# A two-layer decoder on one core: the shared expert's work put inside the routed experts' stage, and the first stage's weights handled in pieces

## The chip, the core and the metric

The kernel runs on one core of one Trainium2 chip. The metric is the device time of one execution in microseconds. The engines are TensorE (PE in the profile, PEld for its weight loads), VectorE (DVE), ScalarE (ACT), GpSimd (POOL) and SyncE (SP, which here only issues DMAs).

## The reference, cut to what matters

The model has 16 sequences of 128 tokens (2048 tokens) of width 512 and two layers. Layer 0 is a quantised Mamba block, a cross attention and a mixture of experts; layer 1 is two attentions and a feed-forward block. Two places matter. The first is the weight quantisation of the Mamba block, once per weight:

```python
def qw(w):
    s = jnp.max(jnp.abs(w)) / 127.0
    return (jnp.clip(jnp.round(w / s), -128.0, 127.0), s)
```

The second is the mixture of experts, with one shared expert that sees all tokens and seven routed ones that see at most 292 tokens each:

```python
def _ffn(x, w1, w2):
    h = x @ w1
    x1, x2 = jnp.split(h, 2, axis=-1)
    return x1 * jax.nn.silu(x2) @ w2
shared_sum = jax.vmap(_ffn, in_axes=(None, 0, 0))(flat_x, shared_w1, shared_w2).sum(0)
...
kept = jnp.take_along_axis(mask.T, sel_idx, axis=1)
w = jnp.where(kept, jnp.take_along_axis(aff.T, sel_idx, axis=1), 0.0)
inp = flat_x[sel_idx]
out = jax.vmap(_ffn)(inp, routed_w1, routed_w2)
routed_sum = jnp.zeros_like(flat_x).at[sel_idx].add(out * w[:, :, None])
return (shared_sum + routed_sum).reshape(B, S, D)
```

## The kernel before, in words

The residual stream X stays in SBUF as 16 tiles of 128 tokens. The stages run one after the other, each an own block of five engine programs, and all engines meet between blocks; inside a block the order on each engine is the order of the code, and semaphores tie the engines together. Products in the experts are made of bf16 high and low parts: a float32 value is split into `h` (a rounded copy) and `l` (the rest), and `split_matmul` (L1088) issues three matmuls, high by high (L1093), high by low (L1094) and low by high (L1095).

**First stage** (`stage_weights`, L205). SyncE loads five weights whole, in the order input projection (4 MB), convolution, x projection, dt projection, output projection (2 MB), and then the first half of x (L234 to L243). VectorE takes the absolute maximum of each weight (L277), GpSimd reduces over partitions (L270), VectorE computes scales and writes int8 (L289), ScalarE widens to bf16 (L257). The next stage (`stage_mamba`) begins with VectorE's row statistics of x (L176 in `ln_stats_dve`), the normalisation and quantising (L358), transposes, and the input products (L435). These wait for all eight diagonal matrices that GpSimd makes (L387). SyncE meanwhile stores the bf16 input projection to memory (L343).

**Routing** (`stage_route`, L1214). After a normalisation stage, ranks and a threshold search decide which tokens each expert keeps. The search is a loop of ten turns on VectorE with one small matmul in each (L1318 to L1333). SyncE stores the kept counts and token weights at the end. GpSimd only makes small matrices there, and ScalarE one sigmoid (L1269).

**Routed experts** (`stage_routed`, L1400). Seven experts go through a pipeline, with a lag for each step. VectorE finds the token rows of expert e by three comparing passes over 2048 counts (`index`, L1529). GpSimd gathers them from memory by indirect DMA (L1464). TensorE transposes them (L1578), ScalarE and VectorE split them (L1499, L1540), TensorE makes the hidden products (L1589), ScalarE and VectorE the gate and its split (L1505, L1551, L1512, L1557), TensorE the output (L1600), VectorE scales by the token weight (L1565), and GpSimd adds the rows to `sums` in memory by indirect DMA (L1475). A scatter waits until the one before has landed; the rows' buffer holds two experts, so VectorE's scaling of expert e waits for the scatter of expert e - 2.
The weights have two float32 slots and three bf16 slots. SyncE loads expert e when expert e - 2 is split (L1441); ScalarE makes the high part (`w_high`, L1493), GpSimd the low part (`low`, L1469). The shared expert counts here as expert 7: its weights are loaded and split at the end of this stage. On GpSimd the order in turn j is gather(j), low(j - 1), scatter(j - 4), and so low(7) stands in turn 8 ahead of scatter(4).

**Shared expert** (`stage_shared`, L1607). Four units of 512 tokens, each with 48 hidden matmuls and 24 output matmuls on TensorE. SyncE loads the routed sums of the unit's tokens (L1628), VectorE adds these to X (L1670), then the unit's own output (L1677).

## Time and profile before

| what | value |
|---|---|
| median of 3 runs | 3669.27 us (3668.11 to 3669.38) |
| the profiled execution | 3671.89 us |
| its span, first to last instruction | 3670.2 us |
| TensorE busy | 3061.2 us, 83% |
| VectorE busy | 2735.8 us, 75% |
| GpSimd busy | 1782.8 us, 49% |
| ScalarE busy | 1619.7 us, 44% |
| mean granted TensorE clock | 0.914 of full speed |

The span is divided by stages, and a stage is bounded by what it waits for, not by the share of busy time over the whole. The view by stretches of time gives, for each stretch, the busy time of each engine, the granted clock and the load of the DMAs. The timeline gives single instructions with their start, their duration and, in brackets, how long the engine had been idle before and who ended that. A long idle time with a releaser on the engine that should be busy is what one looks for.

### The profile page before, as it was taken

What the parts mean: (1) busy time and instruction counts of PE and PEld (TensorE: products, weight loads), DVE (VectorE), ACT (ScalarE), POOL (GpSimd) and SP (SyncE); (2) the same over time, 40 slices, a digit from 0 to 9 for tenths busy, and PEclk for the clock granted to TensorE, in tenths of its full rate; (3) what the DMA queues carried; (4) which work ended last, traced back from release to release, by engine and by line L of the source; (5) the groups of instructions that cost most, each with busy time, mean ns of one, the idle gap of its engine ahead of it and who ended that gap; (6) DMA issues with size and microseconds to landing.
All of it is one profiled execution on the core that took longest, in us unless ns stands there. A gap on an engine that the chain in (4) does not pass through costs nothing. (4 is left out here: it accounts for less than half of the span.)

```text
span 3670.2 us, 63549 instructions
## 1 busy us (share of the span) xinstructions
PE 3061.2 (83%) x17220; PEld 1867.8 (51%) x17434; DVE 2735.8 (75%) x4844; ACT 1619.7 (44%) x2919; POOL 1782.8 (49%) x1229
## 2 busy tenths in 40 slices
PE   2479976599989825568999996977999999969998
PEld 1268853488756623235666663543555555534444
DVE  5679975799877567268888884875888888884555
ACT  3677745777544312114545452433545455432111
POOL 1289961799711006424424241324878888741221
PEclk9689987799999857788999998988999999979999
DMA  3100011000010225312232322332111111110001
GB/s 129 46 1 1 0 46 47 1 1 0 23 49 20 98 91 178 79 68 65 48 86 46 86 46 63 84 63 62 35 36 36 34 34 37 29 38 26 26 26 46
DMA packets 283002, 177.15 MB, mean 48 GB/s; under 512 B 235774, under 2 KB 245486, under 8 KB 280082
## 3 DMA queue, kind: packets, MB, share of 16 engines
q1 hardware_dynamic: 277362, 167.30, 16.3%
q0 software_dynamic: 3920, 8.44, 1.2%
q8 instruction: 49, 0.80, 0.1%
q14 instruction: 55, 0.45, 0.0%
q10 hardware_dynamic: 1616, 0.16, 0.0%
HBM read 100.67 MB, written 20.64 MB: 33 GB/s over the span
## 5 line engine op out<-in xcount | busy, mean ns | idle before, releaser
L740 DVE TENSOR_TENSOR_SCAN X<-wq_in,pair 128x1024 f32<-128x1024 f32 x256 | 562.4, 2265 | 50.6 <-ACT wq_in L705 24.6
L782 POOL TENSOR_TENSOR X<-X,cbc 128x1024 f32<-128x1024 f32 x256 | 540.0, 2138 | 23.7 <-DVE X L740 20.8
L1093 PE MATMUL pair<-arena 128*128 (+2 forms) x1666 | 480.6, 308 | 56.7 <-DMA arena<-arena 46.3
L1094 PE MATMUL pair<-arena 128*128 (+2 forms) x1725 | 503.0, 310 | 6.6 <-DMA arena<-arena 3.3
L1095 PE MATMUL pair<-arena 128*128 (+2 forms) x1727 | 500.2, 310 | 0.2
L834 PE MATMUL pair<-X,ident_f 128*128 128x256 f32 x2048 | 487.7, 381 | 14.4 <-POOL X L782 14.4
L834 PEld LDWEIGHTS pair<-X,ident_f 128*128 128x128 f32 x2048 | 372.0, 191 | 65.1 <-POOL X L782 19.9
L705 ACT ACTIVATE wq_in<-dt,A 128x508 f32 (+1 forms) x512 | 325.2, 707 | 132.7 <-DVE X L740 132.5
L1971 POOL TENSOR_TENSOR arena<-arena 128x320 f32<-128x320 f32 x128 | 126.0, 1005 | 343.7 <-ACT arena L1996 343.7
L2513 POOL TENSOR_TENSOR arena<-arena 128x512 f32<-128x512 f32 x192 | 243.8, 1271 | 87.6 <-DVE arena L2543 87.5
L1094 PE MATMUL pair<-arena,zh 128*128 (+2 forms) x765 | 264.1, 345 | 3.3 <-issue 0.2
L1095 PE MATMUL pair<-arena,zl 128*128 (+2 forms) x768 | 265.1, 345 | 0.2
L1093 PEld LDWEIGHTS pair<-arena 128*128 128x128 bf16 (+1 forms) x1728 | 169.9, 98 | 178.5 <-issue 42.7
L2543 DVE TENSOR_TENSOR arena<-pair,arena 128x512 f32<-128x512 f32 x384 | 251.1, 683 | 7.1 <-POOL arena L2519 2.3
L2519 POOL TENSOR_TENSOR arena<-arena 128x512 bf16<-128x512 f32 x192 | 220.2, 1160 | 49.9 <-ACT arena L2483 49.7
L1093 PE MATMUL pair<-arena,zh 128*128 (+2 forms) x708 | 242.2, 342 | 2.0 <-PEq L1117 1.8
L1095 PEld LDWEIGHTS pair<-arena 128*128 128x128 bf16 (+1 forms) x1728 | 170.3, 99 | 115.8 <-issue 4.3
L1094 PEld LDWEIGHTS pair<-arena 128*128 128x128 bf16 (+1 forms) x1728 | 170.1, 98 | 106.5 <-issue 3.3
L2552 DVE SCALAR_TENSOR_TENSOR X<-pair,arena,X 128x512 f32 (+1 forms) x256 | 189.5, 743 | 1.0 <-PE pair L1095 1.0
L823 PE MATMUL pair<-b_diag,dtuT 128*128 128x256 bf16 x1024 | 156.8, 277 | 13.8 <-DVE X L740 11.4
L1976 POOL TENSOR_TENSOR arena<-arena,minus_half 128x5 f32<-128x5 f32 x64 | 78.0, 1218 | 167.1 <-DVE arena L2109 167.1
L2483 ACT ACTIVATE arena<-arena 128x512 bf16<-128x512 f32 x192 | 120.4, 627 | 80.7 <-POOL arena L2513 80.5
(393 smaller groups left out, 6748.4 us busy)
## 6 DMA issues: line engine op xcount, KB each, us to landing
arena<-in_w_qkv SPq DMA_DIRECT2D x4, 2560.0 KB, 9.1
ff_wf<-in_ff_w SPq DMA_DIRECT2D x11, 768.0 KB, 4.2
cbc<-c_rows SPq DMA_DIRECT2D x8, 1024.0 KB, 7.3
ex_wf<-in_ex_w SPq DMA_DIRECT2D x8, 1024.0 KB, 5.9
arena<-in_w_latent SPq DMA_DIRECT2D x16, 512.0 KB, 3.5
ex_kept<-kept_counts SPq DMA_DIRECT2D x7, 1024.0 KB, 9.3
arena<-arena SPq DMA_TRANSPOSE x384, 2.5
expert_sums<-moe_zeros SPq DMA_DIRECT2D x1, 4864.0 KB, 15.1
```

Source lines behind the costliest of these rows:

```text
L705: ins = act.activation(out[:, :, n, 1:], src[:, :, 1:], ACT.Exp, scale=col(at(c.A, i), nq * SN + n))
L740: dve.tensor_tensor_scan(hst[:, k % RING, :], a, PR[k % 2][:], 0.0, ALU.mult, ALU.add).then_inc(h_ready, 1)
L782: g.tensor_tensor(hst[:, k % RING, :], hst[:, k % RING, :], cbc[:, nq, b0 * SN * P:(b0 + 2) * SN * P], ALU.mult).then_inc(hc_ready, 1)
L823: ins = pe.matmul(out[:, :, hh * HP:(hh + 1) * HP], dtuT[:, s, (b0 + b) * 2 + hh, :], bdiag[:, b0 + b, hh, nq * SN:(nq + 1) * SN, :], star ...
L834: ins = pe.matmul(out, c.ident_f[:], src[:, :, n, :], start=False, stop=(nq == NST // SN - 1 and p == 1 and n == SN - 1))
L1093: pe.matmul(out, lh, rh, start=start, stop=False)
L1094: pe.matmul(out, lh, rl, start=False, stop=False)
L1095: return pe.matmul(out, ll, rh, start=False, stop=stop)
L2513: g.tensor_tensor(A[:, n, :], A[:, n, :], B[:, n, :], ALU.add).then_inc(y_ready, 1)
L2519: g.tensor_tensor(yl[:, s * NQC + n, :], A[:, n, :], yh[:, s * NQC + n, :], ALU.subtract).then_inc(yl_ready, 1)
L2543: ins = dve.tensor_tensor(rows(buf[:, chunk, :]), src, repeated(tab[:, which, chunk, :], 4), ALU.mult)
L2552: dve.scalar_tensor_tensor(xt, b_out[j % 2], at(rsum, i % 4)[:, j:j + 1], xt, ALU.mult, ALU.add).then_inc(x_done, 1)
```

## The change

It has four parts.

- **First stage.** The input projection is loaded in four pieces and the output projection in two, in the order input, output, x, dt, convolution. The absolute maxima are taken piece by piece and joined by two small reductions. The input projection is quantised and widened in four pieces. The row statistics of the first half of x are made at the end of VectorE's program here, and the Mamba stage's first half leaves them out.
- **Routing.** The shared expert's weights are loaded here to their own buffers, ScalarE makes the high part and GpSimd the low part.
- **One stage for all experts.** `stage_shared` is gone. Units 0 and 1 are computed by TensorE at the head, ahead of the first routed transposes, and units 2 and 3 at the end; the hidden products of unit 2 stand around the last routed output. Units 0 and 1 use the routed experts' y buffer as scratch, units 2 and 3 the buffer of kept counts; within each pair both units have the same places, so a unit's high part waits for the output of the one before.
- **The sums.** After the last scatter SyncE loads all four units' routed sums into the place of the float32 weights (three slots, so the fourth load waits for the first addition), and VectorE adds them to X after all shared outputs. The split of expert 7 on ScalarE and GpSimd is gone from the routed pipeline.

The core of the diff:

```diff
+    if not stats_made:
+        with dve.Fori(0, tiles) as t:
+            dve.bn_stats(st[:, bass.ds(t, 1), :].rearrange("p a b -> p (a b)"),
+                         x(t)).then_inc(step.sem, 1)
+        step.n += tiles
...
+                for k in range(KD):
+                    sp.dma_start(in_part(w_in, k), d["w_in"][k * P:(k + 1) * P]).then_inc(ld_in[k], 16)
+                rows = CD * P // 2
+                for k in range(2):
+                    sp.dma_start(out_part(w_out, k).rearrange("p (k n) -> p k n", n=D),
+                                 d["w_mout"][k * rows:(k + 1) * rows].rearrange("(k p) n -> p k n", p=P)).then_inc(ld_out[k], 16)
+                sp.dma_start(w_xp[:].rearrange("p (k n) -> p k n", n=XP),
+                             d["w_xp"].rearrange("(k p) n -> p k n", p=P)).then_inc(ld_w[1], 16)
+                sp.dma_start(w_dt[:], d["w_dt"]).then_inc(ld_w[2], 16)
+                sp.dma_start(w_cv[:].rearrange("p (k n) -> p k n", n=TAPS),
+                             d["w_conv"].rearrange("(k p) n -> p k n", p=P)).then_inc(ld_w[0], 16)
...
+                for k in range(KD):
+                    act.wait_ge(q8_ok, k + 1)
+                    act.activation(in_part(outs[0], k), in_part(q8[0], k), ACT.Copy).then_inc(wb_ok, 1)
+                for i in range(1, 5):
+                    act.wait_ge(q8_ok, KD + i)
                     act.activation(outs[i], q8[i][:], ACT.Copy).then_inc(wb_ok, 1)
...
+                for k in range(KD):
+                    dve.wait_ge(ld_in[k], 16)
+                    dve.tensor_reduce(am_in[:, k:k + 1], in_part(w_in, k), AX.X, ALU.max,
+                                      apply_absolute_value=True).then_inc(parts_ok, 1)
+                for k in range(2):
+                    dve.wait_ge(ld_out[k], 16)
+                    dve.tensor_reduce(am_out[:, k:k + 1], out_part(w_out, k), AX.X, ALU.max,
+                                      apply_absolute_value=True).then_inc(parts_ok, 1)
+                dve.wait_ge(parts_ok, KD + 2)
+                dve.tensor_reduce(am[:, 0:1], am_in[:], AX.X, ALU.max).then_inc(am_ok, 1)
+                dve.tensor_reduce(am[:, 4:5], am_out[:], AX.X, ALU.max).then_inc(am_ok, 1)
+                for i in (2, 3, 1):
+                    dve.wait_ge(ld_w[i - 1], 16)
+                    dve.tensor_reduce(am[:, i:i + 1], ws[i][:], AX.X, ALU.max,
                                       apply_absolute_value=True).then_inc(am_ok, 1)
                 for i in range(5):
                     step(dve.memset(c.mcoef[:, i:i + 1], unit[i]))
...
+                for k in range(KD):
+                    dve.tensor_scalar(in_part(q8[0], k), in_part(w_in, k), inv[:, 0:1], None, ALU.mult).then_inc(q8_ok, 1)
+                for i in range(1, 5):
+                    dve.tensor_scalar(q8[i][:], ws[i][:], inv[:, i:i + 1], None, ALU.mult).then_inc(q8_ok, 1)
+                dve.wait_ge(ld_x, 16)
+                for t in range(HT):
+                    dve.bn_stats(c.st[:, t, :], c.X[:, t, :]).then_inc(stats_ok, 1)
...
+            sp.dma_start(swf[:, 0:N1].rearrange("p (k n) -> p k n", k=KD),
+                         d["ex_w1"][ER].rearrange("(k p) n -> p k n", p=P)).then_inc(sw_in, 16)
+            sp.dma_start(swf[:, N1:].rearrange("p (k n) -> p k n", k=FE // P),
+                         d["ex_w2"][ER].rearrange("(k p) n -> p k n", p=P)).then_inc(sw_in, 16)
...
+            act.wait_ge(sw_in, 32)
+            act.activation(swh, swf[:], ACT.Copy).then_inc(swh_ready, 1)
...
+            g.wait_ge(swh_ready, 1)
+            g.tensor_tensor(swl, swf[:], swh, ALU.subtract).then_inc(swl_ready, 1)
...
+        def home(i):
+            return flat(y[:]) if i < EARLY_UNITS else flat(kc[:])
...
-            load(ER, ER % 2)
+            sp.wait_ge(wl_ready, ER)
+            sp.wait_ge(scat, ER * NR * 16)
+            for i in range(NB):
+                wait(sp, sx_done, i - 2)
+                sp.dma_start(s_sums(i).rearrange("p (t n) -> p t n", t=4),
+                             d["sums"][i * 512:(i + 1) * 512].rearrange("(t p) n -> p t n", p=P)).then_inc(r_in[i], 16)
...
-                if 1 <= j <= ER + 1:
+                if 1 <= j <= ER:
...
-            w_high(ER, ER % 2)
...
+            def shared_high(i, m):
+                act.wait_ge(sgf_ready, i * 2 + m + 1)
+                wait(act, sy_ps, i * 4)
+                act.activation(s_gh(i, m), s_g(i, m), ACT.Copy).then_inc(sgh_ready, 1)
...
+            for j in range(1, ER + 3):
+                if j <= ER:
+                    w_high(j - 1, (j - 1) % 2)
+                if j == 1:
+                    shared_hidden(0)
+                if j == 2:
+                    for i in range(1, EARLY_UNITS):
+                        shared_hidden(i)
...
+            def routed_add(i):
+                dve.wait_ge(r_in[i], 16)
+                dve.wait_ge(sy_done, (i + 1) * 4)
+                xt = flat(c.X[:])[:, i * 4 * D:(i + 1) * 4 * D]
+                dve.tensor_tensor(xt, xt, s_sums(i), ALU.add).then_inc(sx_done, 1)
...
+                if j == 0:
+                    shared_gate(0)
+                if j == 1:
+                    for i in range(1, EARLY_UNITS):
+                        shared_gate(i)
+                        shared_add(i - 1)
+                    shared_add(EARLY_UNITS - 1)
...
+            tail = list(range(EARLY_UNITS, NB))
+            for i in tail[:1]:
+                shared_mul(i, 0)
+                shared_low(i, 0)
+            scale(ER - 1, (ER - 1) % 2)
+            for i in tail[:1]:
+                shared_mul(i, 1)
+                shared_low(i, 1)
+            for i in tail[1:]:
+                shared_gate(i)
+                shared_add(i - 1)
+            for i in tail[-1:]:
+                shared_add(i)
+            for i in range(NB):
+                routed_add(i)
...
+                if e == 0:
+                    pe.wait_ge(sy_done, EARLY_UNITS * 4)
...
+            for i in range(EARLY_UNITS):
+                shared_hidden(i)
+                if i > 0:
+                    shared_output(i - 1)
+            shared_output(EARLY_UNITS - 1)
+            for j in range(2, ER + 3):
+                if j >= 4:
+                    output(j - 4, j % 2)
+                if j < ER + 2:
+                    transpose(j - 2, j % 2)
+                if j >= 3:
+                    hidden(j - 3, (j - 3) % 2)
+            tail = list(range(EARLY_UNITS, NB))
+            for i in tail[:1]:
+                shared_hidden(i, (2, 0))
+            output(ER - 1, (ER - 1) % 2)
+            for i in tail[:1]:
+                shared_hidden(i, (3, 1))
+            for i in tail[1:]:
+                shared_hidden(i)
+                shared_output(i - 1)
+            for i in tail[-1:]:
+                shared_output(i)
...
```

## Rows read from the trace of the kernel before

**Rows 1.** Busy time by stage: stretch, length, engines (instructions), clock, DMA

```profile
0.00:49.80 49.80, 0.00 (x0) 0.00 (x0) 25.46 (x26) 14.35 (x7) 1.57 (x11) 1.00 0.56 196
...
1355.60:1552.00 196.40, 97.50 (x539) 59.40 (x546) 101.27 (x135) 43.92 (x58) 101.15 (x50) 0.74 0.50 145
...
1552.00:1618.80 66.80, 64.11 (x282) 28.49 (x288) 29.37 (x36) 9.37 (x17) 0.01 (x1) 0.97 0.18 63
...
1618.80:3670.00 2051.20, 1869.59 (x10853) 1016.94 (x11028) 1575.30 (x3564) 815.43 (x1803) 966.45 (x813) 0.95 0.20 49
```

**Rows 2.** Timeline of the routed stage's head: start us, us, engine, line, what

```profile
1361.37 2.35 DVE L1529 TENSOR_SCALAR_CACHE_REDUCE ex_compared<-ex_kept,ex_slots 128x2048 f32<-128x2048 f32 x1 [4.48 <-DMA ex_kept<-kept_counts]
...
1365.35 2.76 ACT L1493 ACTIVATE moe_wh<-ex_wf 128x3072 bf16<-128x3072 f32 x1 [63.75 <-DMA ex_wf<-in_ex_w]
...
1380.29 6.04 POOL L1469 TENSOR_TENSOR moe_wl<-ex_wf,moe_wh 128x3072 bf16<-128x3072 f32 x1
...
1394.23 2.76 ACT L1493 ACTIVATE moe_wh<-ex_wf 128x3072 bf16<-128x3072 f32 x1 [14.78 <-DMA ex_wf<-in_ex_w]
...
1398.83 0.42 PE L1093 MATMUL pair<-ex_zh,moe_wh 128*128 128x292 bf16 x1
```

**Rows 3.** Timeline of the routed stage's end and the shared stage's first product

```profile
1515.89 0.38 PE L1094 MATMUL pair<-moe_wl,ex_gh 128*128 128x512 bf16 x1 [1.76 <-DVE ex_gl L1557]
...
1517.84 5.99 POOL L1469 TENSOR_TENSOR moe_wl<-ex_wf,moe_wh 128x3072 bf16<-128x3072 f32 x1 [24.85 <-ACT moe_wh L1493]
...
1532.62 0.61 PE L1093 MATMUL pair<-moe_wh,ex_gh 128*36 128x512 bf16 x1 [14.20 <-DVE ex_y L1565]
...
1552.12 0.58 PE L1093 MATMUL pair<-zh,moe_wh 128*128 128x512 bf16 x1 [16.75 <-PEq L1411]
```

**Rows 4.** Timeline of the first stage and the start of the next

```profile
14.37 0.44 SPq L242 DMA_DIRECT2D w_out_f<-in_w_mout  x1
...
14.78 8.69 DVE L277 TENSOR_REDUCE absmax<-w_in_f 128x1 f32<-128x8192 f32 x1 [14.78 <-DMA w_in_f<-in_w_in]
...
25.99 4.41 DVE L277 TENSOR_REDUCE absmax<-w_out_f 128x1 f32<-128x4096 f32 x1
...
31.46 4.49 DVE L289 TENSOR_SCALAR w_q<-w_in_f,w_inv_scale 128x8192 int8<-128x8192 f32 x1
...
35.98 7.03 ACT L257 ACTIVATE wq_in<-w_q 128x8192 bf16<-128x8192 int8 x1 [19.54 <-DVE w_q L289]
...
50.20 4.84 DVE L176 BATCH_NORM_STATS2 ln_stats<-X  x8 [0.18 <-issue]
...
56.78 9.21 POOL L387 TENSOR_TENSOR conv_diag<-ident_b,wq_cv 128x512 bf16<-128x512 bf16 x8 [25.84 <-SPq L325]
...
69.37 3.60 PE L435 MATMUL pair<-xqT,wq_in 128*128 128x512 bf16 x8 [0.52 <-DVE xqT L364]
```

**Rows 5.** DMA issues, 0 to 60 us: count, KB each, us from issue to landing

```profile
w_out_f<-in_w_mout SPq DMA_DIRECT2D x1, 2048.0 KB, 10.3
```

**Rows 6.** Timelines at 537, 1300, 1312 and 1430 us

```profile
537.50 0.83 DVE L185 TENSOR_TENSOR ln_var<-ln_stats 128x8 f32<-128x8 f32 x1
...
1300.01 1.28 ACT L1269 ACT_TABLE_LOAD   x1 [2.65 <-PEq L1117]
...
1311.94 0.17 DVE L1325 TENSOR_SCALAR bits<-bits 112x7 int32<-112x7 int32 x1
...
1430.19 6.03 POOL L1469 TENSOR_TENSOR moe_wl<-ex_wf,moe_wh 128x3072 bf16<-128x3072 f32 x1
...
1433.08 3.18 DVE L1544 COPY ex_weight<-ex_tokens 128x3 f32<-128x3 f32 x1
```

**Rows 7.** Timeline of the shared stage's end; landing of the four L1628 loads

```profile
1608.17 2.29 DVE L1670 TENSOR_TENSOR X<-X,sh_sums 128x2048 f32<-128x2048 f32 x1
...
1616.58 0.69 DVE L1677 TENSOR_TENSOR X<-pair,X 128x512 f32<-128x512 f32 x1 [0.60 <-PE pair L1095]
...
DMA to landing us min/median/max: 5.1/5.2/8.1
```

More of the change, by code:

```diff
@@ L208, in stage_weights @@
     nc = c.nc
-    ld_w = [c.sem(f"mw_{n}_loaded") for n in ("in", "conv", "x", "dt", "out")]
+    ld_in = [c.sem(f"mw_in{k}_loaded") for k in range(KD)]
+    ld_out = [c.sem(f"mw_out{k}_loaded") for k in range(2)]
+    ld_w = [c.sem(f"mw_{n}_loaded") for n in ("conv", "x", "dt")]
+    parts_ok, stats_ok = c.sem("absmax_parts_ready"), c.sem("row_stats_ready")
     ld_s, ld_x = c.sem("mw_small_loaded"), c.sem("x_loaded")
@@ L1211, in _, with stage_route @@
             staggered(pe, NT, [(0, transpose)] + ([(1, logits)] if gate else []) + beside_t(pe), peel=NT if beside else 2)
-def stage_route(c, d, lg, zeros_out):
+def stage_route(c, d, lg, zeros_out, swh, swl):
     nc = c.nc
@@ L1566, in scale, with shared_mul @@
                                       at(wcol, e)[0:n, r:r + 1], None, ALU.mult).then_inc(y_ready, 1)
-            staggered(dve, ER, [(4, scale), (2, weights), (2, z_low), (0, index), (3, mul(0)), (3, mul(1)), (3, low(0)),
-                                (3, low(1))])
+            def shared_mul(i, m):
+                dve.wait_ge(sh1_ps, i * 2 + m + 1)
+                dve.wait_ge(ssl_ready, i * 2 + m + 1)
+                wait(dve, sgl_ready, i * 2 + m - 1)
+                dve.tensor_tensor(s_g(i, m), bank(c, m), s_silu(i, m), ALU.mult).then_inc(sgf_ready, 1)
@@ new lines, in shared_low, with shared_gate, shared_add @@
+            def shared_low(i, m):
+                dve.wait_ge(sgh_ready, i * 2 + m + 1)
+                dve.tensor_tensor(s_gl(i, m), s_g(i, m), s_gh(i, m), ALU.subtract).then_inc(sgl_ready, 1)
+            def shared_gate(i):
+                for m in range(2):
+                    shared_mul(i, m)
+                for m in range(2):
+                    shared_low(i, m)
+            def shared_add(i):
+                for j in range(4):
+                    dve.wait_ge(sy_ps, i * 4 + j + 1)
+                    xt = at(c.X, i * 4 + j)
+                    dve.tensor_tensor(xt, bank(c, 4 + j), xt, ALU.add).then_inc(sy_done, 1)
@@ new lines, in routed_add @@
+            def routed_add(i):
[3 more added lines that the diff above has]
+                dve.tensor_tensor(xt, xt, s_sums(i), ALU.add).then_inc(sx_done, 1)
+            for j in range(ER + 3):
+                if j >= 4:
+                    scale(j - 4, j % 2)
+                if 2 <= j < ER + 2:
+                    weights(j - 2, j % 2)
+                    z_low(j - 2, j % 2)
+                if j < ER:
+                    index(j, j % 2)
+                if j == 0:
[5 more added lines that the diff above has]
+                    shared_add(EARLY_UNITS - 1)
+                if j >= 3:
+                    for f in (mul(0), mul(1), low(0), low(1)):
+                        f(j - 3, (j - 3) % 2)
@@ L1571, in _, with shared_hidden @@
         @block.tensor
         def _(pe):
+            sw1, sw2 = shared_weights()
+            def shared_hidden(i, parts=(2, 0, 3, 1)):
+                for m in parts:
+                    if i == EARLY_UNITS:
+                        pe.wait_ge(sl_ready if m >= 2 else gf_ready, (ER - 1) * 2 + m % 2 + 1)
+                    wait(pe, ssl_ready if m >= 2 else sgf_ready, (i - 1) * 2 + m % 2 + 1)
+                    for k in range(KD):
+                        ins = split_matmul(pe, bank(c, m), (sw1(swh, k, m), sw1(swl, k, m)),
+                                           (zh[:, k, i * 512:(i + 1) * 512], zl[:, k, i * 512:(i + 1) * 512]), k == 0, k == KD - 1)
+                    ins.then_inc(sh2_ps if m >= 2 else sh1_ps, 1)
@@ new lines, in shared_output @@
+            def shared_output(i):
+                pe.wait_ge(sgl_ready, (i + 1) * 2)
+                if i == EARLY_UNITS:
+                    pe.wait_ge(zl_ready, ER * NR)
+                    pe.wait_ge(y_ready, ER * NR)
+                for j in range(4):
+                    wait(pe, sy_done, (i - 1) * 4 + j + 1)
+                    for k in range(FE // P):
+                        ins = split_matmul(pe, bank(c, 4 + j),
+                                           (s_gh(i, k)[:, j * P:(j + 1) * P], s_gl(i, k)[:, j * P:(j + 1) * P]),
+                                           (sw2(swh, k), sw2(swl, k)), k == 0, k == FE // P - 1)
+                    ins.then_inc(sy_ps, 1)
@@ L1710, in stage_moe @@
         zh, zl = c.zh, c.zl
+        swh, swl = (c.sb(n, [P, N], BF16, ctx=keep) for n in ("shared_wh", "shared_wl"))
         with ExitStack() as early:
```

173 lines of the change are left out of this document (64 added, 109 removed).

## The prediction

> **What bounds the kernel now.** I read the stretches by stage first [rows 1]. Three of them are touched. The first stage (0 to 49.8 us) has no TensorE work: VectorE is busy 25.5 us and the DMAs half the time. The routed stage (1355.6 to 1552.0) keeps TensorE busy for only 97.5 of 196.4 us. The shared stage behind it (66.8 us) is the opposite: TensorE is busy 64.1 us, nearly all of it. So the change moves a TensorE-bound piece into a piece where TensorE waits. The question is how much of its cost fits into the waits, and what the piece pushes back when it is put ahead of the routed work.
>
> The timelines say where those waits are. At the head [rows 2] the first routed hidden product runs at 1398.8, 43 us into the stage. Two chains lead there: VectorE's token index (three passes of 2.35 us for each expert), and the weight slots (GpSimd's low part of expert 0 from 1380.3 to 1386.3, the next load behind it, ScalarE's high part at 1394.2). At the end [rows 3] GpSimd does the shared expert's low part at 1517.8, after waiting 24.9 us for it, and the scatters of experts 4, 5 and 6 stand behind it in its queue. TensorE waits 14.2 us at 1532.6 for one of these, and 16.8 us more before the shared stage begins at 1552.1.
>
> **The first stage.** Now VectorE starts its absolute maxima when all of the 4 MB weight has landed (14.8) and the last one ends at 30.4 [rows 4]. With the weight in four parts and the output weight in two, each maximum runs under the next part's transfer. The bound becomes the landing of all weights. The order of the loads changes, their bytes don't, and x stays last, so I take the landing of the last one now: issued at 14.4 plus 10.3 [rows 4, 5] is 24.7. The three small maxima take 25.99 - 23.47 = 2.5 us together (between the end of the first and the start of the last [rows 4]) and are now last; about 1.5 us of them stands behind the last landing. They end at 26.2 instead of 30.4: 4.2 us. The quantised weight then goes to ScalarE in four parts. ScalarE now starts at 36.0, 4.5 us behind VectorE's start at 31.5; it will start 1.2 us behind, and three more instructions cost it some 0.6 us: 2.7 us more. VectorE gets the eight row statistics (4.8 us [rows 4]) into this stage. Its quantising of 8.3 us (31.5 to 39.8) and these end near 41, and with the 1.2 us of small steps behind them near 42, level with ScalarE; that costs about 0.3. The stage ends 6.6 us earlier.
>
> Removing the statistics from the next stage would give 4.8, but GpSimd's eight diagonals start only at 56.8 and last 9.2, to 66.0, while TensorE's first product is at 69.4 and needs them [rows 4]. GpSimd waited for nothing that the code shows; the profile names SyncE, whose store of the weight is then landing. If this start stays tied to the stage's begin, the product moves to 66.1: 3.3 us, not 4.8. First stage and its follower: **-9.9 us**, bounds -7 and -12.
>
> **Routing.** Its DMAs of 1.5 MB land under VectorE's rank work, and ScalarE, which has only its sigmoid there, makes the high part (2.76 us, the same form as [rows 2]). GpSimd's subtraction of 128x3072 takes 6.0 us and is new here; it should start near 1310.6: the stage begins at 1300.0 [rows 6], the load takes 7.7 (as from 1386.5, just behind GpSimd's low part, to 1394.2 in [rows 2]), the high part 2.8. GpSimd itself has spare time. But [rows 6] show what else it does: while the same subtraction runs from 1430.19 to 1436.22, VectorE's copy of 128x3, begun at 1433.08, ends at 1436.26, with it; and VectorE's 128x8 subtraction or addition, 0.17 us elsewhere, took 0.83 beside GpSimd's tensor work at 537.5. The three index passes, with one SBUF input and an accumulator, run at full speed beside the low part at 1380.3 [rows 2]. In the threshold search, the small tensor_scalar at 1311.94 [rows 6] is thus held until 1316.7. The search is one serial chain, so the stage loses about 4.2 us. Bounds: 0 (none held) and 6.0 (a whole subtraction). I take **+4.2**.
> The Trainium skill, page "SBUF — State Buffer", section "Who interferes with whom", states this as a rule: copies, tensor_scalar without an accumulator and two-SBUF-input operations on VectorE contend with GpSimd for a shared port pair, which the first one keeps for its whole instruction. By that rule the trace's held copy and its unheld index passes both agree, and the loss is between 3.6 and 6 us; without it this term would be 0.
>
> **The head of the merged stage.** I count from the present times (routing's 4.2 left out). TensorE can begin unit 0 at 1355.8 and finish its hidden products near 1368. But ScalarE first waits for expert 0's weights, 1365.35, and 2.76 us of copy [rows 2], and VectorE first does index 0 (three passes from 1361.37 and small steps, 7.5 us, to 1368.9). Activation at 1369.4 after a table load of 1.28 [rows 6], then product, high and low at 0.6 to 0.7 us each (a 128x512 VectorE operation is 0.69 [rows 7]): unit 0's gate ends at 1372.9, 4.0 us during which index 1 waits. Index 1 ends at 1380.4, not 1376.5. TensorE does unit 1's hidden (48 products of 0.216 us: 64.1 us for 288 loads [rows 1], less a cold start) by 1380.5 and unit 0's output (24) by 1385.7. Unit 1's high part waits for that, as both units share their buffers; its low part, two SBUF inputs, then meets GpSimd's low part of expert 0, now 1384.4 to 1390.4, and is held like [rows 6]. Low ends at 1391.8, VectorE adds unit 0, TensorE's output of unit 1 starts at 1392.6 after 6.9 us of idling. After 14.2 and 16.8 us of waiting the products took 0.61 and 0.58, after 1.8 only 0.38 [rows 3]; I add 1.7 us for some ten slow ones. Transposes start at 1400.4; 3.7 us for these and their split; index 2 takes 7.5, to 1411.6; the split of expert 1 and the first routed hidden product come at 1413.1, against 1398.8: 14.3 us. Then expert 3's load: its slot frees 6 us after gather 2, at 1421.5, and with 6.8 us to land it makes ScalarE some 1.2 us late. Head: **+15.5 us**. The nearest rows give the bounds: without the held low part 3.9 less, without the late load 1.2 less, so 10.4; with the slow clock through unit 1 (48 more products at 0.2 us extra) 25.
>
> The turns between are unchanged: the same order on every engine, and GpSimd's low 1 ends before gather 3 is due.
>
> **The tail.** TensorE ends the last routed hidden product at 1514.1 (1515.89 - 1.76 [rows 3]). GpSimd no longer waits for a low part at 1517.8, so scatters 4 and 5 go out when their rows are ready, and the 14.2 us wait goes. From 1514.1 TensorE has 24 + 18 + 24 + 48 + 24 + 24 = 162 products, 35.0 us at 0.216. To that: 0.5 us for the third routed tile; and unit 3's high part waits for unit 2's last output (shared buffers again), so 3.0 us of gate and 2.1 of slow products: 1554.7, and the last addition 1555.5. The routed sums are now added behind all shared ones: three of 2.29 us [rows 7] end at 1562.4; the fourth load must wait for the first of them (1557.9) and lands 5.2 later [rows 7] at 1563.2, so the last ends at 1565.5. VectorE's last operation of this kind now ends at 1617.3 [rows 7]. Tail: **-51.8 us**, bounds -45 (another 7 us of gaps as at the head) and -56 (no gap before unit 3's output, the load hidden). The scatters land by 1533 and the loads of sums by 1542, hidden under TensorE; uncovered they would cost up to 8.
>
> **Sum.** -9.9 + 4.2 + 15.5 - 51.8 = -42.0 us. The profiled execution took 3671.9 us (span 3670.2), 2.6 above the median of 3669.3, so a term of it is as good as one of the median: 3669.3 - 42.0 = 3627.3.
>
> **The rivals.**
> First, GpSimd holds nobody up in routing and at the head: -4.2 and -3.9, 3619. For it: most VectorE work in both places is of the kind that isn't held. Against: [rows 6].
> Second, the head is dearer: the index chain is late by more, as unit 1 runs at the slow clock or each gate waits once more, at 23.5 us instead of 15.5: 3635. For it: three engines hand over in turn there, and the routed stage's mean clock was 0.74 [rows 1]. Against: unit 0's 48 products run without a pause.
> Third, the first stage doesn't do what is said of it: its parts land together near 14.8, since they share the queue's engines, and the diagonals hold the products back entirely: 3.0 us is left of 9.9: 3634. Against: the loads now land in the order of their issue.
> Fourth, slower than before: TensorE, now busier through these stages, gets a lower granted clock in the 2051 us behind them, where it is busy for 1870 us at 0.95 [rows 1]. It decides from a clock lower by (42 + 7) / 1870 = 2.6%; 0.92 would give 3684 or so. Against it: the dense shared stage had 0.97 and the routed one with its gaps 0.74, so in this kernel the clock falls with waiting.
>
> **How the numbers follow.** Forecast 3627.3: 0.50. First rival 0.18, second 0.17, third 0.11, fourth 0.04 (half of it over the bound). About 0.2%, 7 us, is what a measurement of this kernel can tell from no change. The forecast's own range is 3620 to 3634; to hold the first three rivals it becomes 3615 to 3640. All but the fourth and 0.01 of the second's far end are faster: faster 0.95, same 0.03, slower 0.02.
>
> **What would show it.** In the changed profile: the first product of the Mamba stage near 59.5 instead of 69.4; one VectorE tensor_scalar of over 4 us in the search; unit 1's low part 3 to 4 us long beside GpSimd's subtraction; the merged stage some 227 us long, against 263 for the two; no wait of TensorE over 3 us after the last expert; four 2.29 us additions as its last VectorE work. A head shift above 20 us, or a TensorE wait in the tail on a scatter, would prove me wrong.

## The result and the profile after

The changed kernel takes **3626.33 us** (median of 4 runs, 3624.26 to 3630.01) against 3669.32 us for the kernel before on the same chip (4 runs): a ratio of 0.9882, 95% interval 0.9864 to 0.9899, 43.0 us less. The forecast was 3627.3 us in a range of 3615 to 3640. The execution profiled here took 3624.26 us, with a span of 3622.5 us and a mean granted clock of 0.921.

The busy time by stretch answers to [rows 1]. The columns are as there; the stretches are the first stage, Mamba to gating, routing, the merged stage, and everything behind it.

```profile
0.00:42.80 42.80, 0.00 (x0) 0.00 (x0) 31.51 (x43) 14.63 (x10) 1.57 (x11) 1.00 0.65 228
42.80:1288.80 1246.00, 1022.33 (x5518) 757.40 (x5544) 963.64 (x852) 734.84 (x1034) 708.93 (x351) 0.89 0.08 27
1288.80:1349.90 61.10, 7.94 (x28) 6.20 (x28) 41.25 (x223) 4.33 (x3) 10.33 (x6) 0.50 0.09 28
1349.90:1574.60 224.70, 161.15 (x821) 86.84 (x834) 135.59 (x171) 50.36 (x73) 94.94 (x49) 0.87 0.47 139
1574.60:3622.50 2047.90, 1862.90 (x10853) 1015.26 (x11028) 1575.30 (x3564) 814.73 (x1803) 966.34 (x813) 0.95 0.20 49
```

One stage of 224.7 us has taken the place of two of 263.2 (196.4 + 66.8, [rows 1]), with the same 161 us of TensorE work in it. Routing costs 5.5 us of that: it was 55.6 us long (1300.0 in [rows 6] to 1355.6). The last stretch holds the same work as before and isn't touched. It took 2051.2 us before, 2047.9 here, and between 2047.4 and 2053.7 in the experiments' profiles, so those 3.3 us belong to the run and not to the change. They are the larger part of what the spans (47.7 us apart) differ more than the medians (43.0).

Timeline of the first stage and the next one's start, for [rows 4]:

```profile
6.68 2.29 DVE L291 TENSOR_REDUCE absmax_in<-w_in_f 128x1 f32<-128x2048 f32 x1 [6.68 <-DMA w_in_f<-in_w_in]
...
20.86 2.29 DVE L295 TENSOR_REDUCE absmax_out<-w_out_f 128x1 f32<-128x2048 f32 x1 [0.92 <-DMA w_out_f<-in_w_mout]
...
25.84 0.18 DVE L302 TENSOR_REDUCE absmax<-w_cv_f 128x1 f32<-128x32 f32 x1
...
27.07 4.88 DVE L313 TENSOR_SCALAR w_q<-w_in_f,w_inv_scale 128x2048 int8<-128x2048 f32 x4
...
49.73 8.78 POOL L416 TENSOR_TENSOR conv_diag<-ident_b,wq_cv 128x512 bf16<-128x512 bf16 x8 [23.17 <-issue]
...
58.65 3.57 PE L464 MATMUL pair<-xqT,wq_in 128*128 128x512 bf16 x8 [2.70 <-POOL conv_diag L416]
```

The maxima follow the landings one by one (each after the first waits under 1 us for its piece) and end at 26.0. What deserves a look is GpSimd: as before it starts 6.9 us into the Mamba stage, and the profile now puts that down to "issue" and no longer to SyncE.

Timeline of routing, for [rows 6], and of the merged stage's head, for [rows 2]:

```profile
1298.25 5.99 POOL L1330 TENSOR_TENSOR shared_wl<-shared_wf,shared_wh 128x3072 bf16<-128x3072 f32 x1 [3.55 <-ACT shared_wh L1307]
...
1298.65 5.60 DVE L1360 TENSOR_TENSOR candidates<-threshold,bits 112x7 int32<-112x7 int32 x1 [0.27 <-DVE bits L1355]
...
1360.00 2.77 ACT L1580 ACTIVATE moe_wh<-ex_wf 128x3072 bf16<-128x3072 f32 x1 [61.84 <-DMA ex_wf<-in_ex_w]
...
1378.70 6.00 POOL L1556 TENSOR_TENSOR moe_wl<-ex_wf,moe_wh 128x3072 bf16<-128x3072 f32 x1
...
1381.20 4.66 DVE L1701 TENSOR_TENSOR ex_y<-ex_y 128x512 bf16<-128x512 f32 x2 [5.02 <-ACT ex_y L1612]
...
1386.61 0.59 PE L1122 MATMUL pair<-shared_wh,ex_y 128*128 128x512 bf16 x1 [6.17 <-DVE X L1713]
...
1395.35 1.07 PE L1789 MATMUL pair<-ident_f,ex_tokens 128*128 128x128 f32 x8 [0.88 <-DVE X L1713]
...
1407.23 0.42 PE L1122 MATMUL pair<-ex_zh,moe_wh 128*128 128x292 bf16 x1
```

In both places a VectorE subtraction or addition of two SBUF operands begins beside GpSimd's 6 us subtraction and is held until that ends. In the search the addition ends at 1304.25 and GpSimd at 1304.24. At the head GpSimd ends at 1384.70 and the first of unit 1's two low parts at 1385.26, about the length of one such operation later; it took 4.06 us by itself (the other 0.68). An addition of seven numbers in each partition takes 5.60 us. TensorE then idles 6.17 us and makes its next twelve products at 0.59 to 0.64 us instead of 0.38.

Timeline of the merged stage's end, for [rows 3] and [rows 7]; its first line is the last routed hidden product:

```profile
1523.42 0.29 PE L1124 MATMUL pair<-ex_zh,moe_wl 128*128 128x292 bf16 x1
...
1534.71 1.59 POOL L1562 DMA_INDIRECT expert_sums<-ex_y,ex_index  x1 [10.38 <-DVE ex_y L1690]
...
1554.78 1.29 DVE L1701 TENSOR_TENSOR ex_kept<-ex_kept 128x512 bf16<-128x512 f32 x2 [5.21 <-ACT ex_kept L1612]
...
1556.82 0.38 PE L1122 MATMUL pair<-shared_wh,ex_kept 128*128 128x512 bf16 x1 [2.80 <-DVE X L1713]
...
1562.81 6.68 DVE L1719 TENSOR_TENSOR X<-X,ex_wf 128x2048 f32<-128x2048 f32 x3
1570.43 2.29 DVE L1719 TENSOR_TENSOR X<-X,ex_wf 128x2048 f32<-128x2048 f32 x1 [0.94 <-DMA ex_wf<-expert_sums]
```

The waits of 14.2 and 16.8 us of [rows 3] are gone. The longest wait of TensorE behind the last expert is 2.80 us, and the products after it run at once at full speed. Four additions of the routed sums stand last.

### The profile page after: what moved, and what is told of

Its sections match the earlier page's. It is cut to its first block and busy times, and to the rows that moved or that the text cites. A ratio compares the mean times of both kernels' runs of the same rounds, so it can differ in the third digit from the quotient of the medians.

```text
span 3622.5 us, 63529 instructions
## 1 busy us (share of the span) xinstructions
PE 3054.3 (84%) x17220; PEld 1865.7 (52%) x17434; DVE 2747.3 (76%) x4853; ACT 1618.9 (45%) x2922; POOL 1782.1 (49%) x1229
## 6 DMA issues: line engine op xcount, KB each, us to landing
expert_sums<-moe_zeros SPq DMA_DIRECT2D x1, 4864.0 KB, 14.7
```

## The experiments

### The parts add up

The kernel before with the first stage's part of the diff alone, and with the rest of it alone.

```diff
 # run 1: only the first stage
-                for i, (w, src) in enumerate(((w_in, ...
+                for k in range(KD):
+                    sp.dma_start(in_part(w_in, k), d["w_in"][k * P:(k + 1) * P]).then_inc(ld_in[k], 16)
...
 # run 2: only routing and the merged stage
-        stage_routed(c, d, wh, wl)
-        stage_shared(c, d, zh, zl, wh, wl)
+        stage_experts(c, d, wh, wl, zh, zl, swh, swl)
```

> The kernel before with the first part of the change alone (weights in pieces, their order, the early row statistics); all stages from routing on are those of before. Theory (the parts are independent and add up): the first product of the Mamba stage at 58.7 us as with the whole change, 10.7 earlier than before; routing begins at 1288.8; the median is 3669 - 11 = 3658, the experts' two stages are 263 us long as before. Rival (part of this gain is given back later, or comes from elsewhere in the whole change): the first product is early but routing begins at 1292 or later, and the median is above 3662.

> The kernel before with the routing and merged-stage parts of the change alone; the first stage is that of before. Theory (they add up): routing 61.1 us long instead of 55.7, merged stage 224.7 instead of 263.2, sum -33.0, median 3636. Rival (what stages behind the experts gained in the profile of the whole change, 3.5 us in the 2051 us that are left, belongs to the change): the stretch behind is 2048 here too, and 2051 only in the kernel with the first stage alone. If instead it varies from run to run without regard to the change, it falls anywhere between 2047 and 2053 in all of these kernels.

Measured: 3659.43 us (9 runs; ratio 0.997, 0.996 to 0.998), which is 10.4 us less than before, and 3634.78 us (4 runs; ratio 0.9907, 0.989 to 0.9923), 35.1 less. Together 45.5, beside 43.0 for the whole, whose interval runs from 37 to 50 us. The first part's gain is all in the stretch that it touches: the first product comes at 58.28 instead of 69.37, and routing begins at 1288.3 instead of 1300.0. In the stages that they touch the parts do the same alone as together: routing is 61.2 us long in run 2 and the merged stage 224.2, against 61.1 and 224.7 in the changed kernel.

### Who holds VectorE in the search

One part moves the low part to VectorE, the other leaves it on GpSimd in twelve instructions.

```diff
 # run 3
-            g.tensor_tensor(swl, swf[:], swh, ALU.subtract).then_inc(swl_ready, 1)
...
+            dve.tensor_tensor(swl, swf[:], swh, ALU.subtract).then_inc(swl_ready, 1)
 # run 9
-            g.tensor_tensor(swl, swf[:], swh, ALU.subtract).then_inc(swl_ready, 1)
+            for q in range(0, N1 + N2, 256):
+                g.tensor_tensor(swl[:, q:q + 256], swf[:, q:q + 256], swh[:, q:q + 256], ALU.subtract).then_inc(swl_ready, 1)
```

> The changed kernel, with the shared weights' low part subtracted by VectorE, just before the threshold search, and not by GpSimd beside it. Theory (the 5.6 us operation in the search was held by GpSimd's subtraction): all ten operations that make the candidates take 0.17 us again; a 128x3072 subtraction on VectorE costs an estimate of 3.3 us (six times its 128x512 ones, pipelined) on the serial chain; routing is 55.7 + 3.3 = 59.0 us long instead of 61.1. Rival (that operation was slow for a reason of its own, such as waiting for its input): it still takes 5 us, and routing is 61 + 3.3 = 64 us.

> The changed kernel with one edit: GpSimd's subtraction of the shared expert's low part while routing, 128x3072, is made in 12 instructions of 256 columns. Theory (a VectorE operation of the contending kind is held until the GpSimd instruction that runs ends, not until the whole work ends): no VectorE operation of the search takes over 0.7 us, but several are held by up to 0.5 us one after another, the routing stage lies between 58.6 (subtraction on VectorE) and 61.1 (one piece), near 59. Rival (the hold lasts as long as GpSimd has work of this kind, or each later operation is held for a whole piece): one operation of 5 us again, or the stage as long as with one piece, 61 us.

The kernels of this section and the next three were run once each. The changed kernel's own four runs spread over 5.8 us, so a smaller difference of totals says little here, and the lengths of the stages carry the argument.

Timeline of run 3, VectorE:

```profile
1297.33 3.36 DVE L1355 TENSOR_TENSOR shared_wl<-shared_wf,shared_wh 128x3072 bf16<-128x3072 f32 x1
...
1300.60 0.16 DVE L1360 TENSOR_TENSOR candidates<-threshold,bits 112x7 int32<-112x7 int32 x1
```

Timeline of the run in pieces, GpSimd and VectorE:

```profile
1295.92 7.56 POOL L1331 TENSOR_TENSOR shared_wl<-shared_wf,shared_wh 128x256 bf16<-128x256 f32 x12 [3.41 <-ACT shared_wh L1307]
...
1296.47 0.17 DVE L1361 TENSOR_TENSOR candidates<-threshold,bits 112x7 int32<-112x7 int32 x1 [0.27 <-DVE bits L1356]
...
1298.55 0.57 DVE L1366 TENSOR_SCALAR bits<-bits 112x7 int32<-112x7 int32 x1
...
1299.65 0.70 DVE L1373 TENSOR_TENSOR threshold<-threshold,best 112x1 f32<-112x1 f32 x1
...
1302.90 0.60 DVE L1366 TENSOR_SCALAR bits<-bits 112x7 int32<-112x7 int32 x1
```

With GpSimd idle the same addition takes 0.16 us, and the stage is 58.6 us long (3624.61 us in all). In pieces it is 56.3 us long (3622.34), better than on VectorE and better than expected: only three operations were held, by 0.4 to 0.5 us each, though GpSimd worked 7.56 us in all. A hold ends with the GpSimd instruction that runs, not with GpSimd's work; its price is at most the length of that one instruction.

Part of this gain was lost again in both runs. Their merged stages are 226.0 and 226.2 us long, where the other kernels that leave this stage as the change has it have 224.1 to 224.7. TensorE's output of unit 3, behind its 2.80 us wait, began with seven products of 0.48 to 0.64 us instead of 0.38, and the stretch from the last routed hidden product to TensorE's last grew by 1.3 and 1.4 us. In the run in pieces:

```profile
1550.25 0.59 PE L1122 MATMUL pair<-shared_wh,ex_kept 128*128 128x512 bf16 x1 [2.80 <-DVE X L1714]
```

Why these two kernels have them and the others don't stays open.

### What the head costs

Two edits on the changed kernel, each removing one of the two suspects for unit 1.

```diff
 # run 5: units 1 and 3 have gate halves of their own
+            if i % 2:
+                return odd_h[:, m * 512:(m + 1) * 512]
...
-                wait(act, sy_ps, i * 4)
+                wait(act, sy_ps, (i - 1) * 4)
 # run 6: low(0) on GpSimd ahead of gather(1)
+                if j == 1:
+                    low(0)
...
-                if 1 <= j <= ER:
+                if 2 <= j <= ER:
```

> The changed kernel with one edit: the gate halves of units 1 and 3 lie in SBUF of their own (the unused half of the routed tokens' tiles), so ScalarE's high part of unit 1 waits only for unit 0's hidden part, not for its output. Theory (the shared buffer costs the head a turn, and pushes unit 1's low part under GpSimd's 6.0 us subtraction, which holds it): unit 1's low part is done before GpSimd's low part of expert 0 at 1378.7 and takes 0.7 us, unit 1's output stands directly behind unit 0's, no wait of 6.2 us and no slow products behind it; the first routed hidden product comes some 50 us into the merged stage instead of 57.3; in the tail the 2.8 us wait before unit 3's output goes too. Merged stage 9 to 12 us shorter, total near 3615. Rival (the index passes and the gathered rows set the head, and the units stand in their shadow): unit 1 is done earlier but the first routed product moves by under 3 us, total near 3621.

> The changed kernel with one edit: GpSimd makes the low part of expert 0 before the gather of expert 1 instead of behind it, so it runs near 1369 to 1375 instead of 1378.7 to 1384.7. Theory (GpSimd's subtraction holds VectorE's subtraction of two SBUF inputs for its whole length): unit 1's low part at 1381 takes 0.7 us instead of 4.66, the wait of 6.2 us becomes some 2.3 us, the products behind it run at full speed, and the first routed product comes some 5 us earlier; but the mul and low of unit 0 (near 1366 to 1369) may be held in its place. Rival (unit 1's low part is long because of a semaphore or its buffers, not GpSimd): it still takes over 4 us. Total by the theory near 3620, by the rival 3626.

Own buffers, timelines of VectorE, GpSimd and TensorE:

```profile
1373.77 1.29 DVE L1707 TENSOR_TENSOR ex_zl<-ex_y,ex_zh 128x512 bf16<-128x512 f32 x2
...
1376.52 6.04 POOL L1562 TENSOR_TENSOR moe_wl<-ex_wf,moe_wh 128x3072 bf16<-128x3072 f32 x1
...
1384.00 1.06 PE L1795 MATMUL pair<-ident_f,ex_tokens 128*128 128x128 f32 x8 [0.88 <-DVE X L1719]
```

Low part first, timelines of GpSimd, VectorE and TensorE:

```profile
1366.34 6.05 POOL L1556 TENSOR_TENSOR moe_wl<-ex_wf,moe_wh 128x3072 bf16<-128x3072 f32 x1
...
1379.27 1.29 DVE L1703 TENSOR_TENSOR ex_y<-ex_y 128x512 bf16<-128x512 f32 x2 [5.07 <-ACT ex_y L1614]
...
1381.31 0.38 PE L1122 MATMUL pair<-shared_wh,ex_y 128*128 128x512 bf16 x1 [2.80 <-DVE X L1715]
```

Both theories held for unit 1. With own buffers unit 1's low part is made before GpSimd begins, TensorE's wait is gone, the first transposes come 36.6 us into the stage instead of 45.4, and the stage is 214.8 us long instead of 224.7 (3613.21). With the low part first unit 1 still waits for unit 0's output, but its low part takes 1.29 us instead of 4.66, TensorE waits 2.80 us instead of 6.17 and goes on at full speed, and the stage is 218.2 us long. The total of that run, 3621.95, shows only a part of it, because the untouched last stretch took 2053.7 us there. Not all of this is the head's. Measured at the end of the last routed hidden product (173.8 us into the stage in the changed kernel), own buffers bring 6.9 us (166.9) and the low part first 6.4 (167.4); the other 3.0 us of the own buffers fall in the tail, where the wait before unit 3's output is gone too. So of the 15.3 us that the head costs, somewhat under half wasn't TensorE's work but a shared buffer, and a hold that the shared buffer brought about.

### The additions at the end

```diff
+            for i in range(2):
+                routed_add(i)
             for i in tail[-1:]:
                 shared_add(i)
-            for i in range(NB):
+            for i in range(2, NB):
```

> The changed kernel with one edit: VectorE adds the first two routed sums before it waits for unit 3's output, instead of behind all shared additions. Theory (the end of the merged stage is VectorE's queue: three additions of 2.23 us and a fourth behind its late load): two of the four additions run while TensorE makes unit 3's output, the fourth load goes out with the first of them, and the stage ends 5 to 6 us earlier, total near 3620.5. Rival (the sums' loads are not in yet at that time, and VectorE's wait for them delays the last shared addition): no gain, total 3626.

```profile
1556.58 4.48 DVE L1719 TENSOR_TENSOR X<-X,ex_wf 128x2048 f32<-128x2048 f32 x2
1560.98 2.48 DVE L1713 TENSOR_TENSOR X<-pair,X 128x512 f32<-128x512 f32 x4
1563.38 4.48 DVE L1719 TENSOR_TENSOR X<-X,ex_wf 128x2048 f32<-128x2048 f32 x2
```

The loads were in, as VectorE starts the two additions without a wait, and the merged stage is 221.5 us long instead of 224.7, total 3622.01. The gain is 3.2 us and not 5 to 6: the two additions run from 1556.6 to 1561.0, and the last shared one ends 215.3 us into the stage instead of 213.0.

### What GpSimd waits for at the Mamba stage's begin

Three edits: the store of the weight issued only after the diagonals; a small GpSimd product behind the all-reduce; and the diagonals held back until VectorE's first quantised tile as well.

```diff
 # run 4
+                    sp.wait_ge(diag_ready, CD)
                     sp.dma_start(d["wq_in_store"], flat(c.wq_in[:])).then_inc(w_stored, 16)
 # runs 7 and 10
                 g.partition_all_reduce(amr[:], am[:], P, ABSMAX).then_inc(amr_ok, 1)
+                g.wait_ge(amr_ok, 1)
+                g.tensor_tensor(awake[:], c.ident_b[:, 0:8], c.ident_b[:, 8:16], ALU.mult).then_inc(awake_ok, 1)
 # run 10
+                    g.wait_ge(xq8_ready, 1)
```

> The changed kernel, with SyncE's store of the bf16 input projection issued only when GpSimd has made its eight diagonals. Theory (GpSimd's first instruction of the Mamba stage stands still for 6.9 us while this store's 2 MB move, as the profile names SyncE and the code has no wait): the diagonals start within 0.5 us of the stage's begin (42.9), end near 52, and the first product comes at 56.5, bound by the transposes, 2.2 us earlier than 58.7. Rival (GpSimd is held by something else at this place, its own code or VectorE's short operations): the diagonals start at 49.7 as now, and the first product stays at 58.7.

> The changed kernel with one instruction more: behind the all-reduce over partitions in the first stage, GpSimd multiplies 8 columns of the identity (nobody reads the product). It settles what the 6.9 us are between the beginning of the first Mamba stage and GpSimd's first diagonal, which the store's delay left as they were. Theory A (after its custom all-reduce GpSimd needs some 7 us before its next ordinary instruction, and only then): the small product ends near 33, the diagonals start at once at 43, and the first product comes near 52 to 54, when the layer norm lets it; total near 3619. Theory B (the wait belongs to the beginning of the block, whatever GpSimd did before): the small product starts at 26.6 and the diagonals again 6.9 us into the stage; total as before the edit, 3626.

> The kernel with the small GpSimd product behind the all-reduce, and GpSimd's diagonals wait for VectorE's first quantised tile of the layer norm (near 45.5), so that the eight small operations ahead of it run beside nothing of GpSimd's. In the run without this wait the diagonals started at 42.3, each of those operations took 0.84 to 1.01 us instead of 0.17, and the first product came at 59.7, behind the layer norm, instead of 58.65 behind the diagonals. Theory (the two engines hand one port back and forth, so that what GpSimd gains VectorE loses): the small operations take 0.17 us again, diagonals run 45.5 to 54, the layer norm's copies end near 57, and the first product comes at 57 to 58. Rival (the small operations were slow for another reason, such as their first use in the stage): they stay near 0.9 us and the product comes near 60 or later. Total near 3623 in either case.

The store's run, GpSimd and SyncE's queue:

```profile
49.95 8.56 POOL L417 TENSOR_TENSOR conv_diag<-ident_b,wq_cv 128x512 bf16<-128x512 bf16 x8 [23.85 <-issue]
...
58.53 0.34 SPq L373 DMA_DIRECT2D wq_in_store<-wq_in  x1
```

The run with the small product, GpSimd, VectorE and TensorE:

```profile
25.60 0.41 POOL L286 PARTITION_ALL_REDUCE absmax_all<-absmax  x1 [23.31 <-DVE absmax L306]
32.78 0.27 POOL L288 TENSOR_TENSOR awake<-ident_b 128x8 bf16<-128x8 bf16 x1 [6.78 <-issue]
42.31 8.22 POOL L420 TENSOR_TENSOR conv_diag<-ident_b,wq_cv 128x512 bf16<-128x512 bf16 x8 [9.26 <-POOLq L167]
...
42.53 0.84 DVE L184 TENSOR_TENSOR ln_var<-ln_stats 128x8 f32<-128x8 f32 x1
...
48.42 2.40 DVE L391 TENSOR_SCALAR x<-X,ln_mean,ln_rstd 128x512 int8<-128x512 f32 x2
...
59.74 2.74 PE L468 MATMUL pair<-xqT,wq_in 128*128 128x512 bf16 x6 [0.52 <-DVE xqT L397]
```

The run with the diagonals behind the first tile, the same engines:

```profile
42.67 0.17 DVE L184 TENSOR_TENSOR ln_var<-ln_stats 128x8 f32<-128x8 f32 x1
...
45.03 8.98 POOL L422 TENSOR_TENSOR conv_diag<-ident_b,wq_cv 128x512 bf16<-128x512 bf16 x8 [9.57 <-DVE x L391]
...
56.93 3.59 PE L470 MATMUL pair<-xqT,wq_in 128*128 128x512 bf16 x8 [0.52 <-DVE xqT L397]
```

The store isn't it: issued 15.7 us later, it leaves the diagonals where they were (3623.04). The run with the small product settles where the pause belongs. The first ordinary instruction behind the all-reduce starts 6.8 us after it could: the small product does, issued right behind the all-reduce, and the diagonals then start with the block. Without it the diagonals pay, when the block begins. The trace also shows what stands ahead of the pause each time, two instructions on GpSimd's queue; in the changed kernel they belong to the diagonals:

```profile
L416 POOLq MODIFY_POOL_CONFIG  x2: 11/11/11, 42.9 to 42.9; - x2
```

The diagonals follow 6.8 us later. In the kernel before the pair stands at 49.9, 6.9 us ahead of them, and in the run with the small product at 26.0, 6.8 us ahead of that product. No run leaves the all-reduce out, so that the pair is there on its account is inferred from the order.

The expected gain doesn't follow: the product comes at 59.74, 1.1 us later than before the edit (3621.93). The diagonals, about 1 us each, now hold the layer norm's small operations (0.84 us and more instead of 0.17), and TensorE waits for VectorE instead of GpSimd. With the diagonals behind those operations they take 0.17 us again and the product comes at 56.93, 1.7 us earlier than in the changed kernel (3621.29). The pause had kept the two engines apart.

The Trainium skill, page "GPSIMD Engine Reference", section "Instruction dispatch", names a cause of this kind: the first call of a freshly loaded GpSimd routine costs about 6 us in which the profile shows no instruction, counted from an instruction of that name. The 6.78 us here, and 7.15 us at the same place in the run with the diagonals behind, agree in kind and are longer; that the time goes into a load of code was not shown by these runs.

### All mends together

Own buffers, low(0) and low(1) ahead of the gathers behind them, early additions, the small product and the diagonals behind the first tile; the shared low part whole on VectorE in the first of two kernels, on GpSimd in 12 pieces in the second.

```diff
 # the second against the first
-            dve.wait_ge(swh_ready, 1)
-            dve.tensor_tensor(swl, swf[:], swh, ALU.subtract).then_inc(swl_ready, 1)
...
+            for q in range(0, N1 + N2, 256):
+                g.tensor_tensor(swl[:, q:q + 256], swf[:, q:q + 256], swh[:, q:q + 256], ALU.subtract).then_inc(swl_ready, 1)
```

> All mends together, meant to beat both kernels: own buffers for units 1 and 3, GpSimd's low parts of experts 0 and 1 before the gathers behind them, the first two routed sums added early, the shared expert's low part on VectorE ahead of the search, and the diagonals behind the first quantised tile. If they add up: -2.5 in routing, -10 for the buffers, -3 for the additions, -1 in the first stage, and of the 6.5 us that the early low part gave alone at most 3, as unit 1's low part is no longer held anyhow and only the load of expert 2 and 3 remains: 3626 - 18 = 3608, between 3605 and 3612. Rival (with the head shorter, the index passes and the weight loads set the turns, so that the early low parts and the buffers overlap entirely): 3612 to 3614.

> The mended kernel with one edit: the shared expert's low part is on GpSimd again, in 12 pieces of 256 columns, instead of whole on VectorE. Theory (VectorE is the only serial chain of the routing stage, so 3.4 us of work on it cost more than a few holds of under 0.6 us): the routing stage is 56.3 us long instead of 58.6, the merged stage stays at 210, total 3604. Rival (the 2.3 us that the pieces gave in one look belong to the run): 3606, as without the edit.

Measured: 3606.33 us (4 runs; ratio 0.9827, 0.9811 to 0.9844), and **3603.17 us** (5 runs, 3602.28 to 3603.30; ratio 0.9818, 0.9804 to 0.9832). The second is 66.7 us faster than before and 23 faster than the change. Its busy time by stretch:

```profile
1285.40:1341.20 55.80, 7.93 (x28) 6.18 (x28) 36.83 (x223) 4.34 (x3) 11.91 (x17) 0.50 0.11 30
1341.20:1549.50 208.30, 160.17 (x821) 85.88 (x834) 128.14 (x171) 50.47 (x74) 95.31 (x50) 0.89 0.52 149
```

Routing is back at its old length with the split inside it, and the merged stage is 16.4 us shorter than in the change. The single gains of the merged stage were 9.9, 6.5 and 3.2 us, 19.6 in all, and the first kernel's merged stage (210.0 us) is 14.7 us shorter than the change's: the low part first and the own buffers overlap, as both free unit 1's low part of the hold, and by 4.9 us where I had allowed 3.5. Of the 3.2 us between the two kernels 2.8 are routing's (58.6 to 55.8), as expected. The merged stage of the second is 1.7 us shorter than the first's besides, which was not expected; its cause stays open.

## Why the prediction was right, and where it wasn't

The total was right (3627.3 against 3626.33), and each of the four terms is within 3 us. That it agrees to 1 us is luck: the four runs spread over 5.8 us, and misses of 0.8, 1.3 and 2.3 us in three terms cancel in part. The mechanisms were the ones forecast; sizes in three terms were off.

- **First stage: -9.9 forecast, -10.7 in the profile** (69.37 to 58.65) and -10.4 in the run of this part alone. The stage is 7.0 us shorter (6.6 forecast), and the third rival, parts that land together, is out. Behind it 3.7 us came instead of 3.3, by the path that was forecast: before, the product waited 0.52 us for VectorE's copies and the diagonals had ended 3.4 us earlier [rows 4]; now it waits 2.70 us for the diagonals, which take 8.78 us instead of 9.21. That their start stays tied to the stage's begin was right: the pause is paid when the next instruction comes, and in both kernels that is at the block's begin. Only the hint that the prediction took from the profile was wrong, as the store that is named there had no part in it.
- **Routing: +4.2 forecast, +5.5 measured.** The mechanism is the one forecast, and run 3 and run 9 show it; the first rival is out. The size was off, as the load landed after 6.1 us and not 7.7: the subtraction started 9.5 us into the stage instead of 10.6, and thus met the search's first addition of two SBUF operands (5.60 us), not the tensor_scalar that I named.
- **Head: +15.5 forecast, +15.3 measured** (end of the last routed hidden product, 173.8 us into the stage against 158.5). First routed product +14.1 against 14.3, unit 1's low part held by 3.4 us (4.06 instead of 0.68) against 3.9, then TensorE's wait 6.17 against 6.9 and twelve slow products against some ten. From there the stage loses another 1.2 us, the size forecast for the late load of expert 3, and ScalarE does wait for that load (6.69 us, until 1423.86), where before it waited for TensorE. The second rival is out.
- **Tail: -51.8 forecast, -54.1 measured** (49.0 us from the last hidden product to VectorE's last, against 103.1). The step that missed is the 2.1 us of slow products ahead of unit 3's output: the wait came, 2.80 us instead of 3.0, the slow products didn't. The wait alone doesn't decide that: in runs 3 and 9 seven such products did come behind the same wait, and cost 1.3 and 1.4 us. The scatters were hidden, as forecast: the loads of the sums went out at 1542.6.
- **Behind it:** the granted clock is 0.95 as before, so the fourth rival is out.

The Trainium skill, page "SBUF — State Buffer", section "Who interferes with whom", was weighed in the prediction. The holds shown here agree with it: two-input operations and a tensor_scalar were held, the index passes with an accumulator (2.34 us beside GpSimd) were not, and a hold ends with the instruction that has the port.

## What to carry to other kernels

When work is moved beside other work, look for what the two share, not only for free engine time: here a scratch buffer shared by two units cost 9.9 us of the merged stage. GpSimd's long tensor operations beside a serial chain of small VectorE operations cost the chain up to their whole length; cut them into pieces, which cost GpSimd 1.6 us more and the chain 0.7 us instead of 5.5, or order them. A wait that looks removable may be what keeps two engines apart, so look ahead to what the engine that is freed will run beside.

## What the hardware did that I had not expected

- The first ordinary GpSimd instruction behind the all-reduce over partitions started 6.8 to 7.8 us late, both when it came right behind the all-reduce and when it came 16 to 19 us after it, and the profile named "issue" in the changed kernel and SyncE in the kernel before as its cause.
- A hold goes both ways. The small GpSimd product took 0.27 us in one run and 2.16 in another, where it began at 33.30, beside a VectorE tensor_scalar that ran from 33.05 to 35.39; it ended at 35.46.
- In the tail, a wait of 2.80 us behind dense products left TensorE at full speed (0.38 us a product) in the changed kernel and in six of the experiments, and was followed by seven slow products in two others, runs 3 and 9. The 6.17 us at the head was followed by twelve products of 0.59 to 0.64 us.
- Beside the twelve GpSimd subtractions of 0.63 us the search ran five operations of the contending kind; they took 0.17, 0.57, 0.70, 0.22 and 0.60 us. The first and the fourth may have met the gap between two pieces; that was not shown.
